# Pacing scatters and gathers by tiles, a later shared down product, and a later shared part for two blocks, in an attention and mixture-of-experts kernel

## The diff under test

- In the tile stages each scatter and each gather waits until TensorE has finished the up product of a given tile: six scatters in five tiles instead of one after the other, and one gather for each tile instead of two for every second tile.
- shared_down of a block runs one block later, behind the next block's turn and shared_up, and its sum with the residual (take_shared) moves with it.
- The slot assignment becomes five functions. For the first group of a round they still run at the end of the block; for the second group they run behind the first five tiles.
- Blocks 14 and 15 (LATE) only route their tokens in their place; their shared part runs after the last tile, while the last gathers run, and is added straight to the final rows, without the way through DRAM.
- Block 12 has 14 scatters instead of 8, block 13 12 as before, block 14 6 instead of 12.

The diff, without most of its changed semaphore counts and without the bodies of the five functions, whose operations are those of assign:

```diff
...
-                def shared_up(r):
-                    for k in range(4):
+                def shared_up(r, ks):
+                    for k in ks:
...
                 def count(g):
 
-                    pe.wait_ge(S["acc"], 2 * (QB * g + QB - 1))
+                    pe.wait_ge(S["gated"], 4 * min(QB * g + QB, LATE[0]))
...
                 def block_of(r):
                     route(r)
-                    shared_up(r)
+                    if r not in LATE:
+                        shared_up(r, range(3))
+                    if r == LATE[0]:
+                        shared_down(r - 1)
                     if (r + 1) % 8:
-                        turn(r + 1)
+                        turn(r + 1, r + 1)
+                    if r not in LATE:
+                        shared_up(r, (3,))
+                        if r % 8:
+                            shared_down(r - 1)
                     if r + 2 < 8:
                         project(r + 2)
                     if r < 3:
                         make_experts(r)
                     if r % QB == QB - 1:
                         count(r // QB)
-                    shared_down(r)
...
                     for t in range(first, end + 2):
                         if t < end:
                             tile_up(t)
+                        if t == 0:
+                            shared_down(7)
...
                 tiles(1)
+                turn(14, 16)
+                shared_up(14, range(3))
+                turn(15, 17)
+                shared_up(14, (3,))
+                shared_up(15, (0, 1))
+                shared_down(14)
+                shared_up(15, (2, 3))
+                shared_down(15)
...
@@ -1444,13 +1491,16 @@
                     if r + 2 < 8:
                         for pair in range(4):
                             split_y(r + 2, pair)
-                    silu(r, 0)
+                    if r not in LATE:
+                        silu(r, 0)
                     tanh(r)
-                    for k in range(1, 4):
-                        silu(r, k)
-                    g_hi(r)
+                    if r not in LATE:
+                        for k in range(1, 4):
+                            silu(r, k)
                     if (r + 1) % 8:
                         xt_hi(r + 1)
+                    if r not in LATE:
+                        g_hi(r)
...
@@ -1589,11 +1656,12 @@
                         y_lo_odd(r + 2, 1)
                         y_lo_odd(r + 2, 3)
                     g, q = r // QB - 1, r % QB
-                    n = [0, 8, 20, 32, 32]
+                    n = [0, 8, 20, 32, 32] if r < 8 else [0, 14, 26, 32, 32]
                     if g in (0, 2):
                         for k in range(n[q], (n[q] + n[q + 1]) // 2):
                             scatter(g, k)
-                    g_lo(r)
+                    if r not in LATE:
+                        g_lo(r)
...
@@ -1608,11 +1676,14 @@
                     first = 2 * TILES * c
                     for t in range(first, first + 2 * TILES):
                         i = t - first
-                        if 2 <= i < 34:
-                            scatter(2 * c + 1, i - 2)
-                        k = i - TILES
-                        if k >= 2 and k % 2 == 0 and (k - 2) // 2 < JT:
-                            gather(32 * c + (k - 2) // 2)
+                        for n in range(2 * JT):
+                            if 5 + n - n // 6 == i:
+                                pool.wait_ge(S["t_up"], t)
+                                scatter(2 * c + 1, n)
+                        k = i - TILES - 2
+                        if 0 <= k < 2 * JT:
+                            pool.wait_ge(S["t_up"], t)
+                            gather(32 * c + k // 2, (k % 2,))
                         r = norm_at(t + 1, c)
                         if r is not None:
                             rms(r)
@@ -1643,10 +1714,21 @@
                 for r in blocks(1):
                     block_of(r)
                 tiles(1)
-                for u in range(48, 64):
+                for u in range(48, 52):
                     gather(u)
-                    if u % 4 == 3 and u >= 55:
-                        rms(u // 4 - 1)
+                g_lo(14)
+                for u in range(52, 54):
+                    gather(u)
+                rms(12)
+                for u in range(54, 58):
+                    gather(u)
+                rms(13)
+                for u in range(58, 60):
+                    gather(u)
+                g_lo(15)
+                for u in range(60, 64):
+                    gather(u)
+                rms(14)
                 rms(15)
...
                     dve.wait_ge(S["counts"], g + 1)
-                    dve.tensor_copy(F["ranks"][:, :, :].rearrange("p a n -> p (a n)"), ps[:, DOWN_BANK, 0:2 * JT * E]).then_inc(S["counted"], 1)
-
-                def assign(g):
...
+                def total_before(g):
...
+                def first_tiles(g):
...
+                def places(g):
...
+                def slots(g):
...
+                def tile_experts(g):
...
                 def take_shared(r):
 
                     b, q = part(r)
-                    if r:
+                    if r in LATE:
+                        dve.wait_ge(S["add_b"], TPB * (r + 1))
+                    elif r:
                         dve.wait_ge(S["acc_stored"], DMA * r)
                     for k in range(2):
                         dve.wait_ge(S["down"], 2 * r + k + 1)
                         js = slice(2 * k, 2 * k + 2)
+                        if r in LATE:
+                            two = accr[:, r % 2, js, :]
+                            dve.tensor_tensor(two, ps[:, DOWN_BANK + k, :].rearrange("p (j d) -> p j d", d=D), two, ALU.add).then_inc(S["acc"], 1)
+                            continue
                         dve.tensor_tensor(accw[:, js, :], ps[:, DOWN_BANK + k, :].rearrange("p (j d) -> p j d", d=D),
                                           xcur[:, b, q, js, :], ALU.add).then_inc(S["acc"], 1)
...
                 def add_first(u):
                     g, j = u // JT, u % JT
                     row = accr[:, u // 4 % 2, u % 4, :]
-                    if u % 4 == 0:
+                    late = u // TPB in LATE
+                    if late and u % 4 == 0:
+                        dve.wait_ge(S[f"stored{u // 4 % 2}"], DMA * TPB * (u // 8 - 4))
+                    elif u % 4 == 0:
                         dve.wait_ge(S[f"acc_in{u // 4 % 2}"], DMA * (u // 8 + 1))
+                    base = xcur[:, 1, j // TPB, j % TPB, :] if late else row
                     dve.wait_ge(S[f"gathered{u % 4}"], 2 * DMA * (u // 4 + 1))
-                    dve.scalar_tensor_tensor(out=row, in0=gath[:, u % 4, 0, :], scalar=F["mix"][:, g % 2, 0, j:j + 1], in1=row,
+                    dve.scalar_tensor_tensor(out=row, in0=gath[:, u % 4, 0, :], scalar=F["mix"][:, g % 2, 0, j:j + 1], in1=base,
                                              op0=ALU.mult, op1=ALU.add).then_inc(S["add_a"], 1)
...
-                    gated(r, 0)
+                    if r not in LATE:
+                        gated(r, 0)
                     weigh(r)
                     if 9 <= r < 13:
                         normalize(r - 5)
-                    for k in range(1, 4):
-                        gated(r, k)
-                    for m in range(2):
-                        add_gated(r, m)
+                    if r not in LATE:
+                        for k in range(1, 4):
+                            gated(r, k)
                     if (r + 1) % 8:
                         xt_lo(r + 1)
+                    if 1 <= r % 8 and r - 1 not in LATE:
+                        take_shared(r - 1)
+                    if r not in LATE:
+                        for m in range(2):
+                            add_gated(r, m)
                     if r + 2 < 8:
                         y_lo_even(r + 2, 4)
                         y_lo_even(r + 2, 6)
@@ -1917,9 +2023,12 @@
                         bias_lo()
                     if r % QB == QB - 1:
                         take_counts(r // QB)
-                    take_shared(r)
-                    if r % QB == QB - 1:
-                        assign(r // QB)
+                    if r % 8 == QB - 1:
+                        total_before(r // QB)
+                        first_tiles(r // QB)
+                        places(r // QB)
+                        slots(r // QB)
+                        tile_experts(r // QB)
...
                     for t in range(first, end + 1):
                         if t < end:
                             tile_gated(t)
+                        if t == 0:
+                            take_shared(7)
                         if first <= t - 1:
                             tile_glo(t - 1)
                         if t + 2 < end:
                             tile_lo(t + 2)
+                        if t == first:
+                            total_before(2 * c + 1)
```

(171 more changed lines are left out.)

33 lines of the change are left out of this document (13 added, 20 removed).

## The computation

```python
x = x + attention(layernorm(x))
xf = layernorm(x)
for j in range(2):
    gate = xf @ router_W[j] + router_b[j]
    ids = top_k(gate + gate_bias[j], 2)          # 2 of 6 experts for each token
    weights = softmax(where(sel, gate, -inf))
    h = xf @ exp_Wup + exp_bup                   # per expert
    h = silu(h @ exp_Wg + exp_bg) * h
    combined = sum over e of weights[e] * (h @ exp_Wdown + exp_bdown)
    s = (xf @ share_Wup + share_bup).reshape(-1, 2, 256)
    s = silu(s @ share_Wg + share_bg) * s
    y = xf + combined + (s @ share_Wdown + share_bdown).sum(axis=1)
    xf = y * rsqrt(mean(y * y) + 1e-6) * norm_w[j]
out = x + xf
```

## Where the time went without the edit

| | |
|---|---|
| median of three runs | 3165.29 us (3155.06 to 3168.21) |
| profiled execution, own time | 3166.68 us |
| its span | 3164.9 us |
| busy PE, DVE, ACT, POOL | 2737.9, 1918.9, 1722.8, 1946.5 us |
| PE busy, 2840 to 2880 us | 23.14 of 40 us, granted clock 0.64 |
| PE busy, 2880 to 2920 us | 40.00 of 40 us, granted clock 1.00 |
| PE busy, 3080 to 3120 and 3120 to 3160 us | 5.19 and 0.00 us |

### Its profile

One profiled execution on the slowest core, in us unless ns is written; L12 is line 12 of the kernel. 1 busy time (PEld: TensorE's weight loads), 2 busy tenths in 40 slices (PEclk: granted clock), 3 DMA queues, 4 the chain that ended last, 5 costly groups with the idle time before them and its releaser, 6 DMA issues. The chain is left out here.

```text
span 3164.9 us, 57206 instructions
## 1 busy us (share of the span) xinstructions
PE 2737.9 (87%) x13640; PEld 2273.0 (72%) x13640; DVE 1918.9 (61%) x4375; ACT 1722.8 (54%) x4012; POOL 1946.5 (62%) x1743
## 2 busy tenths in 40 slices
PE   5899999999995899999999996898769887758980
PEld 4688877877884688878777785777658776647870
DVE  4777777777763778777777862455523444423453
ACT  2577777777783477777777783332224432113441
POOL 2589888888995589889888985224330323440124
PEclk9899999999997899999999998898879988778995
DMA  3011010000011001001001003633323421122444
GB/s 64 9 25 25 21 25 21 24 21 21 21 25 43 9 22 28 21 21 24 21 21 24 22 21 97 239 113 118 111 96 111 127 73 55 75 80 86 135 147 143
DMA packets 166235, 189.01 MB, mean 60 GB/s; under 512 B 57020, under 2 KB 131010, under 8 KB 165960
## 3 DMA queue, kind: packets, MB, share of 16 engines
q1 hardware_dynamic: 152648, 152.26, 16.2%
q0 software_dynamic: 12288, 33.57, 3.1%
q10 hardware_dynamic: 1024, 0.26, 0.0%
HBM read 101.60 MB, written 79.69 MB: 57 GB/s over the span
## 5 line engine op out<-in xcount | busy, mean ns | idle before, releaser
L363 POOL TENSOR_TENSOR pl<-pr,ph 128x512 fp32r<-128x512 f32 (+3 forms) x1184 | 1376.6, 1188 | 196.8 <-ACT ph L612 168.3
L609 ACT ACTIVATE pr<-ps 128x512 f32<-128x512 f32 (+3 forms) x1280 | 693.2, 542 | 427.8 <-DVE ps L737 185.5
L786 DVE TENSOR_REDUCE part<-ps 128x1 f32<-128x512 f32 (+3 forms) x1152 | 705.5, 618 | 144.6 <-PE ps L446 124.8
L612 ACT ACTIVATE ph<-ps 128x512 fp32r<-128x512 f32 (+3 forms) x1280 | 692.0, 541 | 0.0
L446 PE MATMUL ps<-k_hi,q_parts 128*128 128x512 f32 (+3 forms) x1280 | 496.6, 390 | 46.4 <-DVE part L786 21.9
L460 PE MATMUL ps<-q_parts,k_hi 128*128 128x512 f32 (+3 forms) x1280 | 488.0, 381 | 0.3 <-ACT ph L612 0.2
L480 PE MATMUL ps<-ph,v_hi 128*128 128x512 f32 (+3 forms) x1280 | 476.7, 372 | 9.1 <-POOL pl L363 9.0
L461 PE MATMUL ps<-q_row,k_lo 65*128 65x512 f32 (+3 forms) x1280 | 474.5, 371 | 0.0
L481 PE MATMUL ps<-ph,v_lo 128*128 128x512 f32 (+3 forms) x1280 | 470.3, 367 | 0.0
L482 PE MATMUL ps<-pl,v_hi 128*128 128x512 f32 (+3 forms) x1280 | 467.6, 365 | 0.0
L446 PEld LDWEIGHTS ps<-k_hi,q_parts 128*128 128x128 f32 x1280 | 247.9, 194 | 133.8 <-DVE part L786 57.9
(11 more groups left out here) (201 smaller groups left out, 3861.9 us busy)
## 6 DMA issues: line engine op xcount, KB each, us to landing
work<-x_slots SPq DMA_DIRECT2D x148, 128.0 KB
e_slots<-work SPq DMA_DIRECT2D x148, 128.0 KB
rec<-recip_rows SPq DMA_DIRECT2D x128, 128.0 KB, 3.4
y_latent<-y_sums SPq DMA_DIRECT2D x128, 128.0 KB, 2.9
yg<-y_latent SPq DMA_DIRECT2D x32, 512.0 KB
x_slots<-accr SPq DMA_DIRECT2D x2, 4736.0 KB, 23.8
acc_shared<-accw SPq DMA_DIRECT2D x16, 512.0 KB
accr<-acc_shared SPq DMA_DIRECT2D x16, 512.0 KB
```

The lines of the kernel that those rows point to most:

```text
L363: eng.tensor_tensor(pl[:, s % RING, 0:w], pr[:, s % RING, 0:w], f32(ph[:, s % RING, 0:w]), ALU.subtract).then_inc(sem, 1)
L609: act.activation(pr[:, s % RING, 0:w], src, ACT.Exp).then_inc(S["probs"], 1)
L612: act.activation(ph[:, s % RING, 0:w], src, ACT.Exp).then_inc(S["probs_hi"], 1)
L786: ins = dve.tensor_reduce(dst, src[:, 0:w], AX.X, ALU.max)
```

## Forecast, written ahead of the run

TensorE was taken to set the pace in the mixture layer where it runs, with several stalls being waits. The terms, -50 - 20 + 12 - 30 + 8 = -80 us, gave 3085 us, range 3040 to 3135.

## On the chip

Faster: a run takes 3.9% less time than it did.

The changed kernel takes 3038.94 us (median of four runs, 3036.9 to 3049.84) against 3165.53 us. The ratio is 0.9608 (95% interval 0.9589 to 0.9627), 127 us less. The profiled execution took 3039.41 us.

The account below looks back on a forecast made before the run.

Parts of the forecast that it names:

- the tiles' stop of 23.43 us: Tile stages: one TensorE wait of 23.43 us for "issue" beside back-to-back scatters, which the prediction took as its cause.
- the pacing term: Both tile stages: one scatter for every 0.8 tile spreads the burst; 50 us saved of 55.5 us waiting for "issue".
- collide one by one: Tile stages: part of the collisions would come back singly with spread scatters; already allowed for in the 50 us saved.
- busy without a break once the scatters are over: Tile stages: TensorE was said to run unbroken after the scatters, so the burst was taken as the cause.
- The later product: Mixture blocks: the product one block later no longer waits for GpSimd's low half; 20 us saved outside blocks 9 to 12.
- The forecast loss: Blocks 9 to 12: low half and gathers now stand behind the previous block's product of 4.61 us; 12 us lost.
- Blocks 14 and 15: 30 us forecast: Blocks 14 and 15: routing them alone should take an estimated 15 of 45 us, so 30 us go.
- loss at the end: After the last tile: shared work returns there and adds start later, but no row sum is reloaded; 8 us back.
- The 45 us: Blocks 14 and 15: the stretch from 2766.32 to 2811.35 us, read as the time these two blocks take.
- The strongest way to slower: Paced scatters stall TensorE like the burst, later gathers cost 5 us in four blocks, the end lengthens, later product wins nothing: 3195 us.

## Review

### Why the forecast was right in direction and too small

**The main cause.** The kernel became 127 us faster above all because GpSimd's indirect DMAs in the tile stages no longer follow one another without a break. That part alone, put into the kernel before, took it from 3165.76 to 3074.62 us, 91 us. The other changes together gave the rest, 36 us: the shared down product one block later, the shared part of blocks 14 and 15 at the end, the assignment behind the tiles and the scatters moved from block 14 to block 12. Of these only the move of the shared part was taken back by itself; it is worth about 12 us.

**What the burst did.** The forecast read the tiles' stop of 23.43 us beside the scatters as their doing; the runs confirm that. With only the scatters unpaced again, the changed kernel took 3113.71 us, 75 us more than with the pacing. Rows of the kernel before, inside the second round's burst, show where the time stood (start, us, engine, operation, idle before, released by):

```profile
2823.16 1.56 PE L1318 MATMUL ps<-exp_up,yy 128*128 x6
...
2833.22 0.39 ACT L1474 ACTIVATE work<-ps 128x256 f32<-128x256 f32 x1 [8.17 <-remote]
2833.64 0.42 DVE L1935 TENSOR_TENSOR work<-ps,work 128x256 f32<-128x256 f32 x1 [8.13 <-issue]
...
2844.50 0.39 ACT L1486 ACTIVATE work<-ps 128x256 f32<-128x256 f32 x1 [10.90 <-remote]
```

TensorE's last matmul of this product ends at 2824.72 us by the trace, and ScalarE, idle and waiting only for it, begins at 2833.22. VectorE then follows ScalarE at once. So what comes late is TensorE's word to ScalarE, not the work of ScalarE or VectorE. The last row shown, ScalarE's copy of a down product, starts 18.9 us after TensorE's row of that product had ended. In the changed kernel, beside paced scatters, the same two rows of a tile stand 0.04 us apart:

```profile
2790.88 1.56 PE L1349 MATMUL ps<-exp_up,yy 128*128 x6
...
2792.48 0.38 ACT L1524 ACTIVATE work<-ps 128x256 f32<-128x256 f32 x1 [1.13 <-PE ps L1349]
```

The same happens outside the tiles. In the kernel before, twelve scatters left one after the other while block 14 was routed; TensorE's routing ended at 2755.41 us by its row, and VectorE, which only waited for it, began 5.7 us later:

```profile
2752.68 2.73 PE L1180 MATMUL ps<-router,xt 128*128 128x6 f32 x24
...
2761.13 0.18 DVE L1704 TENSOR_TENSOR gate<-ps,router_b 128x24 f32<-128x24 f32 x1 [7.56 <-remote]
```

The changed kernel still has such a row of scatters: twelve left while block 15 was routed, and VectorE began 3.5 us after the routing's row had ended.

The row of a matmul ends where the profile models its end. Whether the matmul itself ended late or its signal travelled late can't be read from it, and the cause inside the chip stays open. The Trainium skill, Perfetto Trace Analysis, "Summary: the profiler window per engine type", says that a TensorE row closes at an estimated end and hides the actual end and the signal's way; the 8.5 us between the product's row and ScalarE's agree with that, but do not tell which of the two hidden parts they are.

**It is not bytes, and not the queue.** With 32 plain DMAs of the same 128 KB each, to fixed rows, in place of the unpaced scatters, started by GpSimd within 17.15 us, the kernel took 3037.04 us in one run, as fast as with the pacing. They went through the same queue as the indirect ones: its totals are 12288 packets and 33.57 MB with the plain ones as with the unpaced scatters. The DMA engines then moved 192 GB/s in the window beside the writes, against 109 GB/s beside the burst of the kernel before. The Trainium skill, DMA: Bandwidth & Descriptors, section "SWDGE vs HWDGE vs iDMA", says that inside each DMA engine GpSimd's queue and the hardware queues are separate and served in turn; the trace agrees in that the tiles' own loads and stores went on without a pause beside these 32 writes.

**The step that failed: the size of the pacing term, 50 us forecast, 91 measured.** The forecast took only the waits named "issue", 55.5 us in seven, and held some back because spread-out scatters would collide one by one. It also took TensorE to be busy without a break once the scatters are over; that holds only until the gathers begin. Two rows of the tiles' line in the kernel before belong together:

```profile
PE ps L1307 <- issue: 55.5, 7, 23.4
PE ps L1307 <- ACT nn L1480: 31.1, 12, 6.4
```

Together they are 86.6 us; in the changed kernel the line waits 3.6 and 4.2 us, 78.8 us less. The second row is in the main the same lateness: 18.2 of its 31.1 us lie beside the gathers in the second half of the tiles, 8.6 beside the scatters. The program asks for two gathers at every second tile, but GpSimd had to wait before the first of them, for the stores of the first sequence's tiles, and then issued eight without a break; here in the first round:

```profile
2446.01 1.00 POOL L1573 DMA_INDIRECT yg<-e_slots,slot_i  x1 [112.00 <-DMA e_slots<-work]
...
2454.87 0.95 POOL L1573 DMA_INDIRECT yg<-e_slots,slot_i  x1 [0.30 <-issue]
2457.53 0.38 ACT L1486 ACTIVATE work<-ps 128x256 f32<-128x256 f32 x1 [3.19 <-remote]
2458.75 0.55 PE L1307 MATMUL ps<-bias,pick 128*128 128x256 f32 x1 [5.22 <-ACT nn L1480]
```

Two rows of six later in the stage stop TensorE for 2.9 us each; beside the gathers that do come in twos it does not stop. With the gathers unpaced again, scatters still paced, the changed kernel took 3066.17 us, 27 us more. And nothing came back one by one: with one scatter for about 2.4 us (six in five tiles of 2.9 us) in the changed kernel, ScalarE has no wait for "remote" in either stretch of tiles with scatters. The clock adds its share, since the two tile stages together became 89.5 us shorter and these waits 78.8: over 40 us beside the burst of the second round the mean granted clock was 0.63 of 2.4 GHz, and in the 30 us from 2835 us, in which TensorE was busy for 8.14 us, it was 0.50, the level of 1.2 GHz. Six matmuls of a tile's up product then took 2.76 us; at the level of 2.4 GHz they take 1.56.

**The later product: 20 us gained, 12 lost forecast; some 29 gained net.** The wait of the shared down product for GpSimd went from 42.6 to 1.7 us, but TensorE's wait for VectorE ahead of the next shared_up grew from 32.9 to 67.3 us, 43.8 of it in four waits of the second round's blocks. The forecast loss showed: from routing to routing, the blocks that wait for gathers (9 to 12) took 29.9, 30.8, 30.8 and 33.7 us before and 32.0, 33.5, 34.1 and 34.0 after, 8.4 us more. Their chain runs gather, add, routing, shared_up, low half, gather, and the previous product now stands in it. The gain was larger than forecast. The first round's blocks gave about 10 us. Block 8 went from 28.8 to 21.0 us and block 13 from 27.3 to 22.8. With the shared part of blocks 14 and 15 left in place, blocks 8 to 15 took 228.0 us against 247.4. These 19 us also hold the scatters that moved from block 14 to block 12 and the assignment that moved into the tiles; they were not separated.

**Blocks 14 and 15: 30 us forecast, about 23.6 measured, and 10.8 us of loss at the end against 8.** Compared with the same kernel with their shared part in place, the move saves 18.9 us in the blocks and 4.7 us in the second tile stage and gives back 10.9 us; 3050.59 against 3038.94 us says 12 us net, little more than the spread of the runs (3045.16 to 3055.22 against 3036.9 to 3049.84 us). The forecast booked some of these 30 us twice, since the later product, the moved scatters and the moved assignment had already taken some 18 us out of the same two blocks: their periods were 30.9 and 30.5 us before, and 22.6 and 21.1 us with these changes and the shared part in place. The 45 us from which the forecast took them were also misread: the stretch from 2766.32 us starts with the last part of block 14's shared_up, and from block 14's routing to the first tile it was 61.5 us. It is 27.9 us now, not 15, and that the difference of 33.6 us is near 30 is luck. At the end the adds start 22 us after the last tile instead of 10, since VectorE first serves block 14; that is the part of the loss that was foreseen.

**The strongest way to slower** was that paced scatters would stop TensorE as long in sum as the burst did. It did not happen: the tile stages are 45 us shorter each. The time given for it, 3195 us, comes out only if the 40 us of a longer end are set against the 30 us freed; taken as 40 us beyond them, as it is worded, it would be 3225 us.

### What to carry to other kernels

An engine that only issues DMAs can still hold up the engines that compute: where GpSimd issues many indirect DMAs behind one another beside TensorE's work, look at how long ScalarE and VectorE stay idle after TensorE's rows have ended, and spread those DMAs over the work with a wait on a signal that already exists. Look for such rows in the trace and not in the program: gathers that the code spaces out left eight at a time, because they had waited for the same thing. To size such a change, take the length of the stage against its own undisturbed stretch (74 tiles of 2.9 us are 215 us, and the stages took 275 and 273), not one row of the waits: the same lateness is booked under several names. It gives an upper bound, here 118 us; the paced stages took 226 to 231 us, and the gain was some 90. Two parts of a change that shorten the same blocks must not be added from one and the same row of before.

### What the runs showed of the hardware

Indirect scatters of 128 rows, 0.96 us of GpSimd each and 0.30 us apart, made ScalarE begin 8.5, 13.9 and 18.9 us after TensorE's row had ended, and VectorE 5.7 us after, although the DMA engines were busy for only some 30% of such a stretch (28% beside the burst of the kernel before). Plain DMAs of the same size, 0.54 us each, did nothing of the kind at 55%. One scatter for about 2.4 us did not either. Eight and six gathers behind one another stopped TensorE for 2.8 to 5.2 us at a time in the first round's tiles; beside two behind one another it had no stop of over 0.5 us. The cost does not show in GpSimd's busy time (1946.5 us before, 1946.6 after), only in the idle time of the engines that wait for TensorE and then of TensorE itself.
